# Two neighbour sums turned around, biases moved from TensorE to VectorE, the table's clearing moved by one stage

### What is the reference?

```python
x = x + _L0_gnn_ref(_layernorm(x), L0_gnn_W, L0_gnn_b, src, dst)          # sum over neighbours, product, bias, relu, unit rows
x = x + _L0_ffn_ref(...)                                                  # gate: x @ gate_w + gate_b, top 2 of 16
x = x + _L1_gnn_ref(_layernorm(x), edge_index, edge_weight, ...)
...
def _L1_gnn_ref(h6_all, edge_index, edge_weight, W, b, W1, b1, W2, b2):
    ...
    xw = h6_all @ W
    msgs = xw[col_sl] * norm[:, None]
    h7 = jax.ops.segment_sum(msgs, row_sl, num_segments=N) + b
    h = jax.nn.relu(h7 @ W1 + b1)
    out = h @ W2 + b2
    return out
...
def typed_linear(x, node_type, W, b):        # layer 2, four times
    out = jnp.zeros((x.shape[0], W.shape[2]), dtype=x.dtype)
    for t in range(W.shape[0]):
        y = x @ W[t] + b[t]
        out = jnp.where((node_type == t)[:, None], y, out)
    return out
```

### What does the change do?

1. `aggregate` and `aggregate_turned` (the sums of layers 0 and 1) keep the node features stationary and move up to 512 columns of the table; the sums are kept by features and ScalarE copies them straight into the transposed node array, so the two transposes behind the sums go. The table is loaded in smaller pieces (rows of 4 KB in layer 0, 2 KB in layer 1), the mask is stored in strips (rows of 1 KB), and in layer 1 a node's own row is added by products with the identity.
2. Scaling and bias of the sums move into the linear layer behind them; biases of linear layers and gates are no longer one-row products on TensorE, but are spread over all partitions by the load and added by VectorE.
3. The clearing of the table is issued in `key_starts` instead of `read_edges`.
4. `key_starts` makes the low one-hot rows of four columns by one instruction; the typed products of layer 2 take two types in one product of 512 columns.

```diff
+def linear_nodes(nc, st, stage, weight, bias, width, finish, inner_bias=None):
...
+                        sp.dma_start(inner[:, :], inner_bias.rearrange("(c p) -> p c", p=P)).then_inc(inner_loaded, 16)
...
+                    sp.dma_start(b[:, :], bias.partition_broadcast(P)).then_inc(loaded, 16)
...
+                if inner_bias is not None:
+                    pe.wait_ge(inner_ready, KC)
+                    for c in range(KC):
+                        last = nc.tensor.matmul(through[:, 0:width], spread[:, c, :], w[:, c, :], start=(c == 0), stop=(c == KC - 1))
+                    last.then_inc(passed, 1)
...
                     for c in range(KC):
                         last = nc.tensor.matmul(acc[:, t % 4, 0:width], st.aT[:, c, t * P:(t + 1) * P], w[:, c, :],
-                                                start=(c == 0), stop=(b is None and c == KC - 1))
-                    if b is not None:
-                        last = nc.tensor.matmul(acc[:, t % 4, 0:width], st.ones_row[0:1, 0:P], b[0:1, :],
-                                                start=False, stop=True)
+                                                start=(c == 0), stop=(c == KC - 1))
...
+                if b is not None:
+                    dve.wait_ge(loaded, 32)
+                if inner_bias is not None:
+                    dve.wait_ge(passed, 1)
+                    link(nc.vector.tensor_tensor(b[:, :], b[:, :], through[:, 0:width], ALU.add))
                 for t in range(TILES):
                     dve.wait_ge(multiplied, t + 1)
-                    finish(nc, link, t, acc[:, t % 4, 0:width], extra).then_inc(finished, 1)
+                    finish(nc, link, t, acc[:, t % 4, 0:width], extra if b is None else b).then_inc(finished, 1)
...
-                        nc.tensor.matmul(acc3[:, t, :], st.aT[:, c, t * P:(t + 1) * P], w[:, c, :],
-                                         start=(c == 0), stop=False)
-                    for k in range(len(biases)):
-                        last = nc.tensor.matmul(acc3[:, t, :], st.ones_row[0:1, 0:P], b[0:1, k, :],
-                                                start=False, stop=(k == len(biases) - 1))
+                        last = nc.tensor.matmul(acc3[:, t, :], st.aT[:, c, t * P:(t + 1) * P], w[:, c, :],
...
+                for k in range(len(biases)):
+                    link(nc.vector.tensor_tensor(logits[:, :, :], logits[:, :, :], b[:, k, :].unsqueeze(1).to_broadcast([P, TILES, E]), ALU.add))
...
+def take_sums(nc, act, acc, g, w, summed, taken, copied):
+
+    act.wait_ge(summed, g + 1)
+    for half in range(KC):
+        nc.scalar.copy(taken[:, half, g * CHUNK:g * CHUNK + w * P], acc[:, g % 2, half, 0:w * P]).then_inc(copied, 1)
+
+
+def aggregate(nc, st, stage, table, src, mask):
+
+
+
+    view = table[0:NP * NP, :].rearrange("(r d) o -> r (d o)", d=NP)
+    groups = [(t, min(4, TILES - t)) for t in range(0, TILES, 4)]
+    RING = 8
+    STRIP = 4
+    steps = [(g, t0, w, c) for g, (t0, w) in enumerate(groups) for c in range(TILES)]
+    strips = [(g, t0, w, c, min(STRIP, TILES - c)) for g, (t0, w) in enumerate(groups) for c in range(0, TILES, STRIP)]
...
+                def store_strip(s):
+                    g, t0, w, c, cs = strips[s]
+                    sp.wait_ge(diagonal, s + 1)
+                    rows = mask[t0 * P:(t0 + w) * P, c * P:(c + cs) * P].rearrange("(j p) e -> p j e", p=P)
+                    sp.dma_start(rows, block_out[:, s % 2, 0:w, 0:cs, :].rearrange("p j c e -> p j (c e)")).then_inc(stored[s % 2], 16)
+
+                s = 0
+                for n, (g, t0, w, c) in enumerate(steps):
+                    if n >= RING:
+                        sp.wait_ge(used, n - RING + 1)
+                    sp.dma_start(block_in[:, n % RING, 0:2 * w * P], view[c * P:(c + 1) * P, 2 * t0 * P:2 * (t0 + w) * P]).then_inc(loaded[n % RING], 16)
+                    if n >= RING and strip_of(n - RING) > s:
+                        store_strip(s)
+                        s += 1
+                for s in range(s, len(strips)):
+                    store_strip(s)
...
+                for n, (g, t0, w, c) in enumerate(steps):
+                    pe.wait_ge(loaded[n % RING], 16 * (n // RING + 1))
+                    if n >= 4:
+                        pe.wait_ge(compared, n - 3)
+                    for j in range(w):
+                        last = nc.tensor.transpose(turned[:, n % 4, j * P:(j + 1) * P], block_in[:, n % RING, 2 * j * P:2 * (j + 1) * P:2], st.ident[:, :])
+                    last.then_inc(transposed, 1)
+                    if c == 0 and g >= 2:
+                        pe.wait_ge(copied, (g - 1) * KC)
+                    for half in range(KC):
+                        last = nc.tensor.matmul(acc[:, g % 2, half, 0:w * P], src[:, c, half * P:(half + 1) * P], block_in[:, n % RING, 0:2 * w * P:2],
                                                 start=(c == 0), stop=(c == TILES - 1))
-                    last.then_inc(multiplied, 1)
+                    last.then_inc(used, 1)
+                    if c == TILES - 1:
+                        pe.wait_ge(used, n + 1)
+                        pe.sem_inc(summed, 1)
+
+            @block.scalar
+            def _(act):
+                for g, (t0, w) in enumerate(groups):
+                    take_sums(nc, act, acc, g, w, summed, st.aT, copied)
...
+                for n, (g, t0, w, c) in enumerate(steps):
+                    s = strip_of(n)
+                    if c % STRIP == 0 and s >= 2:
+                        dve.wait_ge(stored[s % 2], 16 * (s // 2))
+                    dve.wait_ge(transposed, n + 1)
+                    nc.vector.tensor_scalar(block_out[:, s % 2, 0:w, c % STRIP, :], turned[:, n % 4, 0:w * P].rearrange("p (j e) -> p j e", e=P), 0.0, FAR,
+                                            ALU.is_equal, ALU.mult).then_inc(compared, 1)
+                    if c % STRIP == STRIP - 1 or c == TILES - 1:
+                        dve.wait_ge(compared, n + 1)
+                        own = [t for t in range(t0, t0 + w) if c - c % STRIP <= t <= c]
...
 def relu_into(dst):
-    def finish(nc, link, t, psum, extra):
-        return nc.vector.tensor_scalar(dst[:, t, :], psum, 0.0, None, ALU.max)
+    def finish(nc, link, t, psum, bias_rows):
+        link(nc.vector.tensor_tensor(dst[:, t, :], psum, bias_rows[:, :], ALU.add))
+        return nc.vector.tensor_scalar(dst[:, t, :], dst[:, t, :], 0.0, None, ALU.max)
     return finish
-def copied_into(dst):
-    def finish(nc, link, t, psum, extra):
-        return nc.vector.tensor_copy(dst[:, t, :], psum)
+def relu_of_scaled_into(dst, factor):
+    def finish(nc, link, t, psum, bias_rows):
+        link(nc.vector.scalar_tensor_tensor(out=dst[:, t, :], in0=psum, scalar=factor[:, t:t + 1], in1=bias_rows[:, :], op0=ALU.mult, op1=ALU.add))
+        return nc.vector.tensor_scalar(dst[:, t, :], dst[:, t, :], 0.0, None, ALU.max)
...
 def added_to(dst):
-    def finish(nc, link, t, psum, extra):
-        return nc.vector.tensor_tensor(dst[:, t, :], dst[:, t, :], psum, ALU.add)
+    def finish(nc, link, t, psum, bias_rows):
+        link(nc.vector.tensor_tensor(dst[:, t, :], dst[:, t, :], psum, ALU.add))
+        return nc.vector.tensor_tensor(dst[:, t, :], dst[:, t, :], bias_rows[:, :], ALU.add)
     return finish
...
-    aggregate(nc, st, "l0_sum", count_table, st.a, scaled_into(st.b, st.deg_in), mask)
-    transpose_nodes(nc, st, "l0_turn", st.b)
-    linear_nodes(nc, st, "l0_linear", d["L0_gnn_W"], d["L0_gnn_b"], D, relu_into(st.b))
+    aggregate(nc, st, "l0_sum", count_table, st.a, mask)
+    linear_nodes(nc, st, "l0_linear", d["L0_gnn_W"], d["L0_gnn_b"], D, relu_of_scaled_into(st.b, st.deg_in))
     add_unit_rows(nc, st, "l0_unit", st.b)
@@ -835,9 +844,8 @@
     norm_nodes(nc, st, "l1_norm", st.x, st.a, True)
     linear_nodes(nc, st, "l1_linear", d["L1_gnn_W"], None, D, scaled_into(st.b, st.deg_weight))
-    aggregate_turned(nc, st, "l1_sum", table, st.b, WeightedSum(st.a, st.b, st.deg_weight, d["L1_gnn_b"]))
-    transpose_nodes(nc, st, "l1_turn1", st.a)
-    linear_nodes(nc, st, "l1_head1", d["L1_gnn_W1"], d["L1_gnn_b1"], D, relu_into(st.b))
+    aggregate_turned(nc, st, "l1_sum", table, st.b)
+    linear_nodes(nc, st, "l1_head1", d["L1_gnn_W1"], d["L1_gnn_b1"], D, relu_of_scaled_into(st.b, st.deg_weight), d["L1_gnn_b"])
     transpose_nodes(nc, st, "l1_turn2", st.b)
...
-                    nc.tensor.matmul(acc[:, t % 2, 0, 1, :], typesT[:, t * P:(t + 1) * P], b[:, :], start=True, stop=True)
-                    for k in range(TYPES):
+                    nc.tensor.matmul(shift[:, t % 2, 0:D], typesT[:, t * P:(t + 1) * P], b[:, :], start=True, stop=True).then_inc(multiplied, 1)
+                    for k in range(0, TYPES, 2):
                         for c in range(KC):
-                            last = nc.tensor.matmul(acc[:, t % 2, k, 0, :], st.aT[:, c, t * P:(t + 1) * P], w[:, k, c, :],
```

(163 more changed lines are left out.)

103 lines of the change are left out of this document (38 added, 65 removed).

### What does the profiler show before the change?

The page is one execution under the profiler, slowest core; times in us unless marked ns, Lnnn a source line. Parts: engine busy times, 40 slices in busy tenths (PEclk is TensorE's granted clock), DMA queues, the critical chain, the costliest instruction groups (busy, mean ns, idle before and its releaser), DMA issues. The chain is left out here.

```text
span 10740.3 us, 106204 instructions
## 1 busy us (share of the span) xinstructions
PE 6627.4 (62%) x24956; PEld 4437.1 (41%) x24956; DVE 5511.9 (51%) x19025; ACT 2078.0 (19%) x6913; POOL 4519.2 (42%) x4341
## 2 busy tenths in 40 slices
PE   0633333364959699679866376699565465385538
PEld 0222222253936496446434243565343343233425
DVE  1855555493333422244355755422576676896633
ACT  0000000010002110110200000033476476242002
POOL 0266666554016200530077376000574574254746
PEclk9999999999959796779966566799676677696558
DMA  8122222133808450640477356000565465463237
GB/s 360 36 51 51 51 51 48 29 126 100 285 21 288 147 233 2 204 135 21 201 205 209 81 158 147 21 12 9 141 184 133 126 187 139 138 191 78 47 99 241
DMA packets 825030, 1338.70 MB, mean 125 GB/s; under 512 B 320588, under 2 KB 619335, under 8 KB 801534
## 3 DMA queue, kind: packets, MB, share of 16 engines
q1 hardware_dynamic: 544642, 825.16, 22.8%
q0 software_dynamic: 252784, 482.93, 18.9%
q10 hardware_dynamic: 27072, 24.80, 0.7%
HBM read 1009.98 MB, written 322.44 MB: 124 GB/s over the span
## 5 line engine op out<-in xcount | busy, mean ns | idle before, releaser
L2059 POOL DMA_INDIRECT edge_cells<-graph_place_merged,graph_place_cell x416 | 658.8, 1584 | 465.0 <-DMA edge_cells<-graph_place_merged,graph_place_cell 348.8
L2086 PE MATMUL graph_place_sums<-graph_addend,graph_place_same 128*128 128x2 f32 x832 | 231.9, 348 | 962.8 <-issue 821.9
L2086 PEld LDWEIGHTS graph_place_sums<-graph_addend,graph_place_same 128*128 128x128 f32 x832 | 208.3, 311 | 1172.2 <-issue 1057.7
L353 POOL IOTA f_gate_ranks<- 128x8 int32 (+2 forms) x4 | 0.6, 138 | 1414.2 <-POOLq L172 1404.5
L2640 PE MATMUL l_sums_acc<-l_sums_term,l_sums_hot 128*128 128x257 f32 x928 | 413.9, 598 | 195.4 <-issue 188.2
L2432 PE MATMUL l_scores_own_q<-l_scores_q_in,l_scores_hot 128*128 128x256 f32 x928 | 387.6, 575 | 210.0 <-DVE l_scores_product L2453 98.1
L2628 POOL DMA_INDIRECT l_sums_v_in<-value_rows,l_source_rows x464 | 445.7, 960 | 147.5 <-issue 97.0
L2420 POOL DMA_INDIRECT l_scores_k_in<-key_rows,l_source_rows x464 | 442.3, 953 | 150.2 <-issue 131.8
L2061 POOL DMA_INDIRECT order_table<-graph_records,graph_place_place x416 | 410.3, 986 | 126.8 <-issue 126.8
L3061 PE MATMUL l_0p_acc<-l_0p_term,l_0p_hot 128*128 128x264 f32 x928 | 364.4, 533 | 86.4 <-ACT l_0p_term L3111 39.2
L3061 PE MATMUL l_1p_acc<-l_1p_term,l_1p_hot 128*128 128x264 f32 x928 | 364.3, 533 | 84.0 <-ACT l_1p_term L3111 36.4
(11 more groups left out here) (949 smaller groups left out, 18175.7 us busy)
## 6 DMA issues: line engine op xcount, KB each, us to landing
l_sum_block_in<-edge_cells SPq DMA_DIRECT2D x25, 3200.0 KB, 11.9
l_sum_rows<-edge_cells SPq DMA_DIRECT2D x25, 3200.0 KB
edge_cells<-graph_zero_run SPq DMA_DIRECT2D x78, 1024.0 KB, 23.9
graph_place_rows<-order_key_rows SPq DMA_DIRECT2D x104, 768.0 KB, 4.1
l_2s_count_in<-edge_cells SPq DMA_DIRECT2D x150, 512.0 KB, 4.4
order_place_rows<-order_key_rows SPq DMA_DIRECT2D x16, 2048.0 KB
order_part<-l_sums_total SPq DMA_DIRECT2D x232, 132.0 KB, 2.6
order_part<-l_0p_total SPq DMA_DIRECT2D x232, 132.0 KB, 2.8
```

Source lines behind the costliest of these rows:

```text
L2059: pool.indirect_dma_start(out=table, out_offset=bass.IndirectOffsetOnAxis(ap=cell[:, n % 3, k:k + 1], axis=0), in_=merged[:, n % 3, k, :], ...
L2086: nc.tensor.matmul(sums[n % 2][:, 2 * k:2 * k + 2], same[:, c % (2 * RING), :], lanes.addend[:, c, :], start=True, stop=True).then_inc(sum ...
```

### How long did it take before?

| what | us |
|---|---|
| median of three runs | 10735.6 (10730.25 to 10743.94) |
| the profiled execution, own time | 10742.02 |
| its span | 10740.3 |
| TensorE busy in the span | 6627.4 (62%) |
| VectorE busy | 5511.9 (51%) |
| GpSimd busy | 4519.2 (42%) |
| ScalarE busy | 2078.0 (19%) |

### Faster or slower?

New time over old: 0.9651, so faster.

| | median, us | runs |
|---|---|---|
| before | 10737.15 (10730.25 to 10743.94) | 4 |
| after | 10364.16 (10351.74 to 10369.97) | 4 |

Ratio 0.9651, 95% interval 0.9634 to 0.9668: faster by 3.5%. The profiled execution took 10365.94 us, its span is 10364.2 us, and the mean granted clock is 0.821 (0.812 before).

The account below looks back on a forecast made before the run. Stages run one after another, each giving back what its own limit loses (both sums bound by TensorE): -145 - 156 - 50 - 7 - 19 = -377, about 10,360 us, with a range of 10,290 to 10,430 us.

Parts of the forecast that it names:

- Clearing: Clearing's 205 us of issuing beside the 176 us key count: end at about 280 instead of 426 us, -145.
- Biases in the linear stages: Three biased linear stages come near the 23 us of the one without bias, plus some 4 us: 3 x -52 = -156.
- Gates: A gate's 150 products take 0.25 us each; the gates lose 200 of them: -50 us.
- Sums and the transposes behind them: Layers 0 and 1: smaller first loads against own rows, together -7 us; two transposes gone, -19 us.
- a danger (half rate): Moved table columns, strided in layer 0, or smaller loads halve both sums' rate: about 11,080 us; slower by over 0.2%, 0.03.
- One-hot writes: Key counting: VectorE's wider one-hot writes should be neutral.
- The typed products: Typed products, whose columns are unchanged: nothing counted.

### Why was the prediction right in its total, and where it missed?

The forecast was 10,360 us, the time 10,364.2. The main causes of the gain are two parts that have nothing to do with the sums: the biases taken off TensorE (222 us in the trace: 164 in linear stages, 58 in gates) and the clearing moved by one stage (140 us by undoing it alone). The turn of the sums, the largest part of the edit, gave 7 to 8 us in its own stages when it alone was undone, and 1 us between the traces before and after, against a forecast of 26. The linear stages (8 us more than forecast), the gates (8), the one-hot writes (4) and the rest of the kernel (5) made up for it, so that it is luck that the total came within 5 us.

- **Clearing, forecast -145.** Right, and shown by undoing it alone: with the clearing back in the reading stage the kernel took 10,504 us, 140 more. The reasoning was that a stage doesn't end while its queue still issues, so 205 us of clearing beside idle engines should hide 176 us of key counting. The trace has it so: clearing from 68 to 270 us, VectorE busy for 168 us of it. That the number came so close is luck, as two misses within the term cancel. The forecast let the reading stage end near 75 us and the clearing at 280. But the stores of that stage, no longer beside the clearing, were issued in 6.5 us instead of 15.0 (15.1 in the run with the clearing put back), so that it ended at 68 us and the clearing at 270: the next stages start 157 us earlier, some 12 more than forecast. Then the table filling's first loads queue up behind the last of the clearing and take 17.6 us from issue to use instead of 4.3; 13 us go back there. The Trainium skill says in "DMA: Bandwidth & Descriptors", section "Queues, rings and completion order", that each transfer engine takes the descriptors of a ring in order. The trace agrees: those four loads land 20.2 us after their issue by their median, where 4.1 us is the median of all such loads before.

- **Biases in the linear stages, forecast -156.** Right in the mechanism, and short by 8 us: the three stages lost 164 us (79.3 to 25.6 us in layer 0, 169.6 to 58.9 us in layer 1's head, which holds the other two). The cost was the product over a single row, not the third product of a tile: with the same number of products over all 128 rows, in the kernel before, a stage took 34.6 instead of 79.3 us and the whole kernel 129 us less. In layer 0's linear stage the granted clock is 0.50 (1.2 GHz) while every third product covers one row, and 0.96 of 2.4 GHz when all cover 128. The clock is not all of it: in the kernel before, records of full products start 427 ns apart (216 when all products cover 128 rows), but four of the six steps of a tile, those around its one-row product, take 559 to 589. The six records of a tile at 427 ns would make 64 us a stage by estimate, so that some 15 of the 79 us lie in the one-row products beyond the clock.

- **Gates, forecast -50.** They lost 58 us (37.7, 47.7 and 37.0 to 21.6 each), by the trace; no run undid this part alone. Here the clock stayed at 0.50 without any one-row product: what went is only the time of the bias products, 100 of them or 200 records, at 0.29 us a record instead of the 0.25 that the forecast took from the mean of all. The other products of a gate cover 128 rows, but only 8 or 16 columns each.

- **Sums and the transposes behind them, forecast -7 and -19: this step failed.** From the first load to the linear stage, layer 0 went from 373.9 to 375.4 us and layer 1 from 373.8 to 370.9, 1.4 us less in both together. With the sums and transposes alone put back, the two took 376.2 and 374.9 us, a little more than in the kernel before; from there comes the gain of 7 to 8 us. Two terms were mis-sized. First, the transposes: almost the whole gap of 10.0 us between sum and linear stage was counted as theirs, but TensorE works only 6.1 us in it, and 6.3 and 5.8 us of gap remain without them; 4 us each went. Second, the sums were expected to become 7 us shorter together and became 5.2 and 1.6 us longer. What was left out in layer 0 is the stride, which the forecast named as a danger (half rate) but gave no place in its sum: the table's counts lie at every second float, and as moving operand they take 612 ns a record of 512 columns against 592 when contiguous. With layer 1's columns laid out like that too, its records went from 592 to 612 ns and its sum from 365.1 to 377.4 us. By that measure layer 0 pays about 12 us for it, and would by estimate take some 357 us without, 7 less than before, which is about what was forecast; layer 0 with contiguous columns was not run. In layer 1, where the columns are contiguous, the smaller first load came as expected (TensorE's first product 5.6 us after the issue, against 12.4 before), and TensorE's busy time grew by 9.1 us, where 9 were forecast for the own rows (their records cover 12.3 us).

The Trainium skill says in "Advanced Engine Details and Errata", section "SBUF Cachelines", that a line has 16 bytes and that at least two hits on a line are needed for full performance. Every second float makes just two hits on such a line, so by that rule the stride would be free and layer 1's sum would have stayed at 365 us; the run with strided columns shows 377.4, and the measurement decides.

- **One-hot writes, forecast neutral.** They gave 5 us in the first counting (138.6 instead of 143.8 us), which the clearing hides, and 3.8 us in the second, which counts. The typed products, for which nothing was counted, stayed at 110 us each.

- **What stays open.** With the sums alone put back the kernel took 10,389 us, 25 above the changed one, and measured side by side with it on another chip 10,368.6 against 10,351.5. Only 7 to 8 us of these 25 and 17 lie in the stages that differ. The rest lies in untouched stages full of gathers and scatters. Such stages vary without any edit too: the table filling took 1630.0 us in one profiled execution of the changed kernel and 1623.4 in another. Whether the rest belongs to the program or to this scatter was not settled. Why a gate stays at half clock is open too.

### What carries over to other kernels?

Where stages end together, look for a queue that still issues while every engine idles: moving such transfers under the next stage is worth at most the shorter of the two (here 176 us), less the overlap that they had with their own stage before (the clearing began at 45 us and now begins at 68) and less what the first loads of the stage behind lose in the same queue (13 us). A bias as a one-row product can cost far more than its own time, since a whole stage ran at half clock with it (79.3 us, against 34.6 with the same products over 128 rows); the check is the granted clock of that stretch beside one without it. Turning a product around saved little here (7 to 8 us of some 750), where the same number of columns moves, and a stride that cost the products nothing in the stationary operand (379 ns with it and without) was paid for in the moving one (612 against 592 ns).

### What did the runs show of the hardware that was not expected?

- Each of the two records of a float32 product of 512 columns takes 592 ns with contiguous and 612 ns with 8-byte steps in the moving operand; over a sum with 600 such records this was 12.3 us (365.1 to 377.4).
- One-row products of 256 columns between full ones held the granted clock of a stage at 0.50; zero rows added to make them 128 rows high brought it to 0.96, and the stage from 79.3 to 34.6 us.
- TensorE was busy for 91 us instead of 143 in the one-hot and product part of the key counting, without that part becoming much shorter (138.6 us instead of 143.8): VectorE was the limit in both (busy for 138.5 us after, 143.8 before).
